# Attention cell and quantised feed-forward layer on eight cores: the order of all stages laid anew

## The diff under test

Nothing that is computed for the output changes, and no function does; the tables that place the work have new entries. All of `START_AT` (the places of the first two chunks) is new, most of `STAGE` (chunks 2 to 7) and some of `GATE` and `FFN`. The low parts of y that VectorE makes are those of ten units now, not eleven, and mostly other ones. The zero matmuls ahead of unit 7 go from 5 to 14, those ahead of unit 15 from 9 to 10. The loads of the weights, keys and values have another order. The pauses between GpSimd's operations are those of the places in the tables: no instruction makes them.

```diff
 START_AT = {
...
-    ("gmax", 0): -114, ("side_a", 0): -114, ("side_b", 0): -114,
+    ("gmax", 0): -120, ("side_a", 0): -116, ("side_b", 0): -116,
...
-    ("hhi", 1): -12, ("state", 1): -12, ("hlo", 0): -10, ("hlo", 1): 2, ("r", 0): 4, ("r", 1): 40,
+    ("hlo", 0): -12, ("hhi", 1): -12, ("state", 1): -10, ("hlo", 1): -2, ("r", 0): 10, ("r", 1): 38,
 }
 STAGE = {
-    "x_stats": (-198, -189), "x_rstd": (-187, -196), "q_norm": (-180, -181), "T_act": (-167, -174), "T": (-175, -175),
-    "rside": (-75, -76), "decay": (-70, -64), "inter": (-65, -71), "kg": (-70, -70), "hint": (-62, -68),
+    "x_stats": (-198, -186), "x_rstd": (-195, -187), "q_norm": (-185, -184), "T_act": (-155, -173), "T": (-171, -177),
+    "rside": (-75, -76), "decay": (-67, -61), "inter": (-66, -69), "kg": (-73, -63), "hint": (-63, -66),
...
-    "coef": (-15, -16), "hn": (-15, -20), "hT": (-11, -11), "hfull": (-13, -12), "hhi": (-5, -8), "hlo": (-15, -14),
-    "r": (24, 15),
+    "coef": (-16, -16), "hn": (-15, -20), "hT": (-11, -11), "hfull": (-12, -11), "hhi": (-5, -8), "hlo": (-10, -12),
+    "r": (23, 5),
 }
 FFN = {
-    "part0": 0, "part1": 8, "part2": 11, "part3": 15, "tanh": 16, "y": 0, "yhi": 24, "ylo": 22, "fc2": 38, "z": 41,
-    "low": 29,
+    "part0": 0, "part1": 8, "part2": 11, "part3": 15, "tanh": 17, "y": 2, "yhi": 25, "ylo": 24, "fc2": 38, "z": 40,
+    "low": 33,
 }
-W2 = {"bc": -42, "raw": -36, "hi": -16, "lo": 0}
+W2 = {"bc": -42, "raw": -37, "hi": -15, "lo": -1}
 WARM = {
-    ("T", 0): 12, ("T", 1): 7, ("T", 2): 7, ("arg", 0): 5, ("arg", 1): 7, ("hT", 0): 5, ("score", 0): 5, ("hn", 1): 2,
-    ("exp", 0): 2, ("weigh", 1): 2, ("q_norm", 2): 2, ("stile", 0): 1, ("q_norm", 0): 9, ("decay", 1): 4,
-    ("exp", 1): 1,
+    ("T", 0): 14, ("T", 1): 6, ("score", 1): 1, ("T", 2): 6, ("arg", 0): 5, ("arg", 1): 7, ("hT", 0): 5,
+    ("score", 0): 6, ("hn", 1): 3, ("side_b", 0): 1, ("q_norm", 2): 3, ("x_stats", 2): 2, ("hhi", 0): 3,
+    ("stile", 0): 1, ("q_norm", 0): 3, ("decay", 1): 1, ("o_stats", 0): 2, ("G_act", 0): 1, ("state", 1): 2,
 }
-LOW_DVE = [2, 3, 4, 6, 9, 22, 23, 24, 25, 30, 31]
+LOW_DVE = [1, 3, 6, 14, 15, 20, 22, 23, 29, 31]
 FILL = {
-    (7, 0): 5, (15, 0): 9,
+    (7, 0): 14, (15, 0): 10,
 }
-AGAIN = {1: 5, 2: 1, 6: 3, 7: 4, 8: 1, 9: 3, 10: 7, 11: 10, 12: 13, 13: 4, 14: 2}
-KEYS_AHEAD, VALUES_AHEAD = -32, -40
+AGAIN = {1: 4, 2: 4, 3: 1, 7: 4, 8: 6, 9: 3, 10: 10, 11: 8, 12: 11, 13: 6}
+KEYS_AHEAD, VALUES_AHEAD = -50, -30
...
+            load_x(2)
             load_w1(0)
-            load_x(2)
             load_x(3)
             load_w2(0)
+            load_w2(1)
+            load_w1(1)
+            load_w1(2)
             load_k(1)
...
```

More of the change, by code:

```diff
@@ L26 @@
 START_AT = {
[L27 to L41, removed]
@@ L42 @@
-    ("hhi", 1): -12, ("state", 1): -12, ("hlo", 0): -10, ("hlo", 1): 2, ("r", 0): 4, ("r", 1): 40,
+    ("q_norm", 0): -294, ("wq", 0): -287, ("T", 0): -254, ("x_rstd", 0): -252, ("T", 1): -248, ("x_stats", 0): -222,
+    ("T_act", 0): -216, ("G_k", 0): -199, ("x_stats", 1): -178, ("x_rstd", 1): -166, ("G_q", 0): -161,
+    ("q_norm", 1): -154, ("T_act", 1): -154, ("x_rstd", 2): -154, ("G", 0): -154, ("q_norm", 2): -150,
+    ("G_act", 0): -148, ("x_stats", 2): -146, ("T", 2): -142, ("stile", 0): -142, ("T_act", 2): -140,
@@ new lines @@
+    ("x_rstd", 3): -140, ("score", 0): -138, ("T", 3): -136, ("x_stats", 3): -132, ("kg", 0): -130,
+    ("q_norm", 3): -126, ("cum", 0): -124, ("gmax", 0): -120, ("side_a", 0): -116, ("side_b", 0): -116,
+    ("arg", 0): -116, ("kg", 1): -116, ("T_act", 3): -110, ("side_c", 0): -104, ("rside", 0): -104, ("lin", 0): -104,
+    ("exp", 0): -104, ("arg", 1): -102, ("ET", 0): -102, ("h_rstd", 0): -102, ("rside", 1): -100, ("h", 0): -100,
+    ("score", 1): -100, ("exps", 0): -96, ("upd", 0): -94, ("weigh", 0): -92, ("fl", 0): -92, ("exp", 1): -90,
@@ new lines @@
+    ("fac", 0): -88, ("weigh", 1): -84, ("ln_bc", 0): -82, ("hout", 0): -82, ("ln_sb", 0): -78, ("state", 0): -78,
+    ("norm", 0): -74, ("h_stats", 0): -72, ("hs", 0): -68, ("hint", 1): -58, ("hout", 1): -58, ("h", 1): -56,
+    ("x1", 0): -56, ("decay", 1): -50, ("norm", 1): -50, ("o_rstd", 0): -50, ("inter", 1): -48, ("hn", 0): -48,
+    ("o_stats", 0): -44, ("G_act", 1): -42, ("h_stats", 1): -42, ("G", 1): -40, ("h_rstd", 1): -40, ("coef", 0): -36,
+    ("hs", 1): -32, ("hfull", 0): -32, ("hT", 0): -28, ("x1", 1): -28, ("o_stats", 1): -22, ("o_rstd", 1): -22,
@@ L43 @@
+    ("upd", 1): -20, ("hhi", 0): -18, ("hn", 1): -16, ("hT", 1): -16, ("coef", 1): -14, ("hfull", 1): -14,
+    ("hlo", 0): -12, ("hhi", 1): -12, ("state", 1): -10, ("hlo", 1): -2, ("r", 0): 10, ("r", 1): 38,
 }
 STAGE = {
-    "x_stats": (-198, -189), "x_rstd": (-187, -196), "q_norm": (-180, -181), "T_act": (-167, -174), "T": (-175, -175),
-    "rside": (-75, -76), "decay": (-70, -64), "inter": (-65, -71), "kg": (-70, -70), "hint": (-62, -68),
-    "arg": (-62, -65), "exp": (-64, -65), "score": (-61, -65), "weigh": (-59, -59), "upd": (-53, -53),
@@ L49 @@
-    "state": (-54, -54), "h": (-55, -53), "hout": (-55, -50), "norm": (-54, -54), "h_rstd": (-40, -39),
-    "h_stats": (-40, -39), "hs": (-35, -39), "o_rstd": (-24, -30), "x1": (-22, -29), "o_stats": (-19, -24),
-    "coef": (-15, -16), "hn": (-15, -20), "hT": (-11, -11), "hfull": (-13, -12), "hhi": (-5, -8), "hlo": (-15, -14),
-    "r": (24, 15),
+    "x_stats": (-198, -186), "x_rstd": (-195, -187), "q_norm": (-185, -184), "T_act": (-155, -173), "T": (-171, -177),
+    "rside": (-75, -76), "decay": (-67, -61), "inter": (-66, -69), "kg": (-73, -63), "hint": (-63, -66),
@@ L53 @@
+    "arg": (-63, -65), "exp": (-66, -66), "score": (-61, -62), "weigh": (-59, -60), "upd": (-52, -53),
+    "state": (-51, -52), "h": (-54, -53), "hout": (-53, -49), "norm": (-54, -53), "h_rstd": (-39, -43),
+    "h_stats": (-34, -39), "hs": (-34, -39), "o_rstd": (-23, -23), "x1": (-22, -26), "o_stats": (-20, -22),
+    "coef": (-16, -16), "hn": (-15, -20), "hT": (-11, -11), "hfull": (-12, -11), "hhi": (-5, -8), "hlo": (-10, -12),
+    "r": (23, 5),
 }
 GATE = {
-    "G": -102, "G_act": -99, "cum": -96, "gmax": -91, "side_a": -91, "side_b": -84, "side_c": -82, "lin": -80,
@@ L57 @@
-    "exps": -83, "fl": -76, "fac": -70, "ET": -72,
+    "G": -102, "G_act": -100, "cum": -96, "gmax": -91, "side_a": -91, "side_b": -84, "side_c": -81, "lin": -80,
+    "exps": -83, "fl": -77, "fac": -66, "ET": -71,
 }
 FFN = {
-    "part0": 0, "part1": 8, "part2": 11, "part3": 15, "tanh": 16, "y": 0, "yhi": 24, "ylo": 22, "fc2": 38, "z": 41,
-    "low": 29,
+    "part0": 0, "part1": 8, "part2": 11, "part3": 15, "tanh": 17, "y": 2, "yhi": 25, "ylo": 24, "fc2": 38, "z": 40,
+    "low": 33,
 }
 W1_AT, W1_STEP = -80, 4
-W2 = {"bc": -42, "raw": -36, "hi": -16, "lo": 0}
+W2 = {"bc": -42, "raw": -37, "hi": -15, "lo": -1}
@@ L339, in _ @@
             sp.dma_start(s_raw[NJ + 1:NJ + 2, :], ln_scale.rearrange("(o d) -> o d", o=1)).then_inc(l_rows, 16)
+            load_x(2)
             load_w1(0)
-            load_x(2)
             load_x(3)
             load_w2(0)
+            load_w2(1)
+            load_w1(1)
+            load_w1(2)
             load_k(1)
-            load_w1(1)
             load_x(4)
-            load_w1(2)
             load_w1(3)
+            load_w1(4)
             load_x(5)
-            load_x(6)
-            load_w1(4)
+            load_v(1)
+            load_w2(2)
             load_w1(5)
             load_w1(6)
-            load_v(1)
-            load_w2(1)
             load_w1(7)
-            load_w2(2)
             load_w2(3)
@@ L362, in _ @@
             load_w2(7)
+            load_x(6)
             load_x(7)
```

## The computation

```python
ig = (concat(q, k, v) @ igate_w.T + igate_b).T
fg = (concat(q, k, v) @ fgate_w.T + fgate_b).T
cs = cumsum(log_sigmoid(fg), axis=1)
log_D = where(tril, cs[:, :, None] - cs[:, None, :], -inf) + ig[:, None, :]
m = max(log_D, axis=-1, keepdims=True)
C = (q_h @ k_h.T / sqrt(64)) * exp(log_D - m)
h = (C / (maximum(abs(C.sum(-1)), exp(-m)) + 1e-6)) @ v_h
x = x + layernorm(h) * ln_scale
hn = layernorm(x) * ln_gamma + ln_beta
y = silu(hn @ dequant(fc1_q, fc1_scales) + fc1_bias)
out = x + 0.5 * (y @ dequant(fc2_q, fc2_scales) + fc2_bias)
```

## Where the time went without the edit

| | |
|---|---|
| time, median of 3 runs | 282.23 us (282.05 to 309.52) |
| the profiled execution's own time | 281.98 us |
| its span, slowest core (0) | 280.1 us |
| spans of the 8 cores | 276.7 to 280.1 us |
| PE busy | 263.7 us, 94% |
| DVE busy | 205.4 us, 73% |
| ACT busy | 172.7 us, 62% |
| POOL busy | 114.7 us, 41% |

### One profiled run, no edit

One profiled execution on the slowest core, in us unless ns is written; L12 is line 12 of the kernel. 1 busy time (PEld: TensorE's weight loads), 2 busy tenths in 40 slices (PEclk: granted clock), 3 DMA queues, 4 the chain that ended last, 5 costly groups with the idle time before them and its releaser, 6 DMA issues.

```text
span 280.1 us, 4920 instructions; the slowest of 8 cores (276.7 to 280.1 us)
## 1 busy us (share of the span) xinstructions
PE 263.7 (94%) x1759; PEld 221.7 (79%) x1759; DVE 205.4 (73%) x492; ACT 172.7 (62%) x286; POOL 114.7 (41%) x135
## 2 busy tenths in 40 slices
PE   6998899899997996899999998999999999999995
PEld 5786787687886884789888786798898888888883
DVE  4378789998879989747787849658949857765652
ACT  1434767948979278686469388774585673635340
POOL 7140323823999643453634703444617330011300
PEclk9999999999999999689999999999999999999999
DMA  6999994300010000000051000000020000110002
GB/s 157 276 310 282 296 315 158 112 2 1 0 40 0 2 0 0 4 0 2 0 184 44 1 0 2 0 2 0 37 78 0 0 2 0 40 38 0 1 2 75
DMA packets 15390, 17.27 MB, mean 62 GB/s; under 512 B 884, under 2 KB 11252, under 8 KB 15366
## 3 DMA queue, kind: packets, MB, share of 16 engines
q1 hardware_dynamic: 15078, 16.65, 19.6%
q10 hardware_dynamic: 288, 0.31, 0.4%
HBM read 14.86 MB, written 2.10 MB: 61 GB/s over the span
## 4 chain that ended last, share of the span: by engine, by line
PE 61%; DVE 20%; issue 8%; DVEq 6%; POOL 4%; ACT 0%; POOLq 0%
PE ZZ L1009 23%; PE YY L982 16%; DVE ybuf L683 5%; PE SA L1183 5%; PE SC L953 3%; PE SC L1135 2%; PE SC L1018 2%; PE SC L1161 2%; PE SC L1026 2%; DVE w_raw L934 2%; DVEq L856 2%; DVE g_r L718 1%; DVE hst L855 1%; DVE g_cs L709 1%; DVE nrms L841 1%
## 5 line engine op out<-in xcount | busy, mean ns | idle before, releaser
L683 DVE SCALAR_TENSOR_TENSOR ybuf<-YY,ccol,ybuf 128x256 f32<-128x256 f32 x192 | 83.6, 476 | 31.9 <-PE YY L982 27.6
L982 PE MATMUL YY<-hhi,w 128*128 128x256 f32 x256 | 69.4, 293 | 8.3 <-DVE ybuf L683 7.3
L517 ACT ACTIVATE ybuf<-YY,ccol 128x256 f32<-128x256 f32 x64 | 32.7, 563 | 57.6 <-PE YY L982 57.4
L982 PE MATMUL YY<-hlo,w 128*128 128x256 f32 x256 | 66.3, 282 | 0.0
L982 PEld LDWEIGHTS YY<-hhi,w 128*128 128x128 f32 x256 | 48.7, 190 | 17.5 <-DVE ybuf L683 11.2
L1009 PE MATMUL ZZ<-w2h,yhi 128*128 128x512 f32 x128 | 52.6, 411 | 0.1
L982 PEld LDWEIGHTS YY<-hlo,w 128*128 128x128 f32 x256 | 48.7, 190 | 4.3
L418 POOL TENSOR_TENSOR ylo<-yfull,yhi 128x512 fp32r<-128x512 f32 x21 | 27.2, 1295 | 58.6 <-ACT yhi L532 58.6
L1009 PE MATMUL ZZ<-w2h,ylo 128*128 128x512 f32 x128 | 50.8, 397 | 0.0
L1009 PE MATMUL ZZ<-w2l,yhi 128*128 128x512 f32 x128 | 50.5, 394 | 0.0
L1009 PEld LDWEIGHTS ZZ<-w2h,ylo 128*128 128x128 f32 x128 | 24.3, 190 | 5.7
(11 more groups left out here) (143 smaller groups left out, 446.7 us busy)
## 6 DMA issues: line engine op xcount, KB each, us to landing
w_raw<-q SPq DMA_DIRECT2D x16, 512.0 KB, 10.9
kT<-ctxT SPq DMA_DIRECT2D x4, 512.0 KB, 6.4
vaug<-ctx SPq DMA_DIRECT2D x8, 256.0 KB, 4.9
out<-xr SPq DMA_DIRECT2D x8, 256.0 KB, 2.2
xr<-x SPq DMA_DIRECT2D x7, 256.0 KB, 9.1
xr<-x ACTq DMA_DIRECT2D x1, 256.0 KB, 3.4
staged<-gate_wT SPq DMA_DIRECT2D x1, 96.0 KB
ccol<-cols ACTq DMA_DIRECT2D x1, 44.0 KB, 4.0
```

Of the source, the lines that this page charges most:

```text
L517: last = act.activation(ybuf[:, u % 2, js], ypsum[0][:, js], ACT.Identity, bias=b1c[:, j:j + 1], scale=s1c[:, j:j + 1])
L683: last = dve.scalar_tensor_tensor(out=acc, in0=ypsum[k % 2][:, js], scalar=s1c[:, k * NJ + j:k * NJ + j + 1], in1=acc, op0=ALU.mult, op1=A ...
L982: last = pe.matmul(ypsum[k % 2][:, js], w1[:, k, j * P:(j + 1) * P], ht[:, n % 2, k, :], start=ht is hhi, stop=ht is hlo)
```

## A guess before measuring

TensorE was taken to bound the kernel wherever the units run, so a new order could gain only where it waits. The sum was 282.2 - 3.4 (clock) + 1.0 (zero matmuls), so 279.8 us, likely between 275.0 and 284.5.

## Timing with the edit

Faster: a run takes 1.6% less time than it did.

The kernel after takes 277.2 us (median of 4 executions, 276.88 to 277.27); the kernel before, on the same chip, 282.14 us (280.86 to 309.52, where the highest is an execution with one die at a lower clock, which the comparisons leave out). The ratio of what is left is 0.9838 with a 95% interval of 0.9804 to 0.9871: 1.6% faster, 4.6 us. The profiled execution took 277.27 us with a span of 275.5 us on its slowest core; its cores lie between 273.6 and 275.5 us, and the clock is 0.999 or 1.000 on all of them.

The account below looks back on a forecast made before the run.

Parts of the forecast that it names:

- move work between two engines that have idle time: Low parts of y, ten units on VectorE instead of eleven: work only moves between engines with idle time; no gain counted.
- The lost clock: TensorE at 98 to 126 us, granted clock 0.88: about 3.4 us lost, regained if the clock holds on all cores.
- The nine more zero matmuls at 1.0 us: Ahead of unit 7, 14 for 5: about 0.2 us each, up to 1.9 us, put at 1.0 as some falls into waits.
- The way to the other side: Ahead of unit 7: clock drops on more cores, nine run lower, 1.9 us plus new 1.86 us wait: 286 us; slower 0.09.
- I count nothing for the opening: Opening of the kernel: loads are reordered, but no shorter wait for VectorE could be shown and transfer time stays; gain zero.

## Review

### Why the prediction was right, and which of its steps failed

The prediction was 279.8 us, from 275.0 to 284.5, most likely within 2%. Measured were 277.2 us and a ratio of 0.984: inside the range and on the right side. The sum behind it was not right.

**Main cause.** On the mean of the eight cores the span is 3.9 us shorter, and the largest part of that is one that the prediction left out: in two places of the kernel before, an operation of VectorE was held off by GpSimd's, and TensorE waited for the sums behind it. The first is VectorE's subtraction for the low part of y of unit 2 (a unit is 256 columns of the hidden layer). It took 4.09 us beside an unbroken run of GpSimd operations, where the same operation takes 0.64 elsewhere, and TensorE waited 1.42 us. The new order gives this subtraction to GpSimd, and unit 4 falls from 8.94 to 7.37 us on every core. With that one entry changed in the kernel before, unit 4 took 7.27 us, the cores at full clock ended at 275.6 us and not 277.3, and the time fell by 1.1% (0.4 to 1.8); with one of two other entries changed as well it fell by 0.8 and 0.9%. The second is an addition for chunk 5, 1.36 us where its median is 0.76; it ended only behind a GpSimd subtraction that had started before it. The new order puts the sums ahead of it, and unit 12 falls from 5.65 to 4.99 us on the mean of the cores. (In four kernels in which either could come first, the addition took 0.75 us and unit 12 4.6 to 4.7 us on the 14 cores on which it did, 1.7 and 5.6 to 5.7 on the other 18.) Together that is 2.2 us on the mean of the cores, and 2.1 of the 4.6 us on core 0, the slowest. That core's other 2.5 us are the clock of unit 7, which gave nothing on the five cores that had kept it; late values in unit 11 cost 0.9 us on two cores.

**The low parts "move work between two engines that have idle time": this step failed.** Busy shares of 73% for VectorE and 41% for GpSimd said that there was room; they don't show that one engine can keep the other from working. The 4.09 us were to be seen in VectorE's timeline before the change, in an operation with a median of 0.68 us, and the 1.42 us wait of TensorE at 90 us pointed there.

**The lost clock, "if the clock then holds on all cores, 3.4 us go": right in kind, too large in size.** The clock does hold: of the cores of all executions 57% fell before and none after. But on core 0 unit 7 fell from 11.31 to 8.83 us, 2.5 us and not 3.4. The difference of 3.4 us between cores 0 and 7 held 1.1 us by which core 0 had begun its units later (52.5 against 51.4 us). And at half clock part of TensorE's longer work lay in time in which it would have waited: behind the zero matmuls 0.31 us of waiting were left on core 0, 0.64 on core 7. For the slowest of eight cores the clock was worth less still when it alone was kept: with two entries of the new order in the kernel before (VectorE's operation on `g_base`, a step of the gates, one tick later, and 14 and 10 zero matmuls) 1 core of 72 fell, and the time was 0.36% less (0.1 to 0.63), 1.0 us. With the low part of unit 2 moved too it was 0.79% less (0.42 to 1.16), no more than with the low part alone, so the two gains were not seen to add up. What the kept clock gives within the whole change isn't shown.

**The nine more zero matmuls at 1.0 us: this step failed.** The price of about 0.2 us each was read where five took 1.08 us, at the lower clock; at full clock fourteen took 1.76. And in the new order they cost nothing: unit 7 starts 9.63 us behind unit 6 with fourteen and 9.64 with five, since VectorE's sums set that start. The prediction had seen the wait in front of them but not that a wait could come to stand behind them. That is what the order did: VectorE's operation on `g_base` went behind the sums, the wait of 1.86 us fell to 0.99, and the time came back behind the zero matmuls, where the nine more fill it.

**The way to the other side was half seen.** The prediction feared that the waits ahead of the zero matmuls drop the clock as before, on more cores, and that the nine more then run at the lower level: 286 us. With the fourteen zero matmuls alone in the kernel before, the clock fell on seven of eight cores in the profiled execution, and the fourteen took 3.19 us on one of them: the mechanism that was feared. The time stayed the same (ratio 0.9986), as the falls became shorter. The moved operation on `g_base` alone gained nothing either (ratio 1.0016, and 33% of the cores fell).

**"I count nothing for the opening": borne out as far as the runs show.** Unit 0 started 0.5 us earlier on the mean of the cores, but kernels with the old opening began it anywhere from 51.5 to 52.0 us, and units 0 to 3 took 0.2 us longer.

**What the prediction didn't have at all: late values.** GpSimd's `kg` waited 1.8 to 4.0 us for the values of chunk 5 before, and up to 1.0 after, and unit 11 went from 8.73 us on two of the eight cores to 7.81 on all. With the low part, the moved operation and the zero matmuls all changed in the kernel before, the time was 0.79% less, half of the change's 1.62%, and the slowest core of the profiled execution was one on which GpSimd waited 4.16 us for these values. That they and the addition in unit 12 are the remaining gain is read from the traces: the earlier store, the later `kg` and the later addition were not run alone, and how the rest divides among them stays open.

So the time landed in the range in part by luck, because errors cancelled: a clock gain put at 3.4 us that was 2.5 on the slowest core and 1.0 of the time when it alone was kept, a cost of 1.0 us that was none, and gains in unit 4 (1.6 us), in unit 12 (0.7) and from the late values that weren't counted.

### What to carry to other kernels

Look for the longest execution of each repeated operation, not for its mean: one of 4.09 us among ten of about 0.68 cost TensorE 1.6 us on every core here, and its cause was on another engine that looked idle. Where a matmul engine must wait, put filler work where the wait is, and check by the row of the next real matmul that it still waits: fourteen zero matmuls behind the wait of 1.86 us ran in part at half clock and gained nothing. On several cores the slowest sets the time, so read the clock and the waits on all of them; a stall that hits two cores of eight can count in full.

### What was not expected of the hardware

A held-off operation of VectorE did not get its turn when the GpSimd operation that it met ended: it started at 84.20 us, and the GpSimd operations from 84.18, 85.44 and 86.45 us all ran first. The second of the two that GpSimd's timeline shows from 86.45 us on took 1.71 us by itself, where the one at 84.18 took 1.29, so it was probably held in turn while VectorE had its 0.64. It was 4.07 to 4.10 us on all eight cores. The Trainium skill, SBUF — State Buffer, "SBUF: two separate sides", calls the shared pair of ports an exclusive lock and not a bandwidth split; the trace agrees as far as durations show it: the 4.09 us are about those of the three GpSimd operations and 0.64 more. In unit 12, where the addition and the GpSimd subtraction started 0.1 us apart, the one that came second ended only behind the first, whichever it was (the addition took 1.7 us and not 0.75, the subtraction 1.81 and not 1.29).

The granted clock fell to 0.50 (1.2 GHz) where no single wait was over 1.86 us and TensorE had worked for 2.6 us between that wait and one of 1.20 us before it. It fell on some cores and not on others of the same execution, with the same waits to within 0.05 us: in the profiled execution of the kernel before, on cores 0, 5 and 6. What sets a core apart was not found. Nor did a longer wait bring more falls: with the low part of unit 2 moved alone the wait was 2.18 us, and 8 of 24 cores fell.
